# Attention with five instead of four pairs of heads taken for both query halves first, a wider spread of the side work, and residual loads issued ahead of the weight tiles

**Trace summary.** How to read it: one execution, slowest core, us unless ns; L and a number is a source line. 1 busy time by engine, 2 the same in 40 slices (tenths; PEclk the granted TensorE clock), 3 DMA queues, 4 the chain that set the end, 5 groups by cost and what they waited for, 6 DMA issues and landing times.

```text
span 2990.5 us, 42966 instructions; the slowest of 8 cores (2941.8 to 2990.5 us)
## 1 busy us (share of the span) xinstructions
PE 2870.0 (96%) x15194; PEld 1308.7 (44%) x15194; DVE 1344.5 (45%) x1761; ACT 908.2 (30%) x986; POOL 176.5 (6%) x335
## 2 busy tenths in 40 slices
PE   5999898887999999999999999999999999999999
PEld 2444444432444444444444444444444444444444
DVE  5444343364643344436444456334334446334374
ACT  5788899875211111111111110111111111111110
POOL 0000000001111000000000000111000000000000
PEclk9999999988889999999999999999999999999999
DMA  7011311224566455556555568655444446455574
GB/s 168 16 27 27 54 27 30 64 62 94 104 106 88 74 95 96 95 95 146 99 100 102 103 143 197 119 75 77 84 96 95 95 96 145 97 101 101 102 159 135
DMA packets 106491, 283.51 MB, mean 95 GB/s; under 512 B 29104, under 2 KB 46640, under 8 KB 86576
## 3 DMA queue, kind: packets, MB, share of 16 engines
q0 software_dynamic: 47408, 202.20, 38.8%
q1 hardware_dynamic: 58880, 78.55, 8.5%
HBM read 439.63 MB, written 34.73 MB: 159 GB/s over the span
## 4 chain that ended last, share of the span: by engine, by line
PE 88%; DMA 5%; issue 2%; DVE 2%; ACT 2%; SPq 0%; DVEq 0%; POOL 0%; ACTq 0%; POOLq 0%
PE ps_f L1403 55%; PE ps_f L1435 15%; PE ps_f L814 7%; PE ps_f L884 5%; PE ps_f L783 3%; ACT pbuf L949 2%; DMA mat<-bsp 1%; PE ps_f L738 1%; DMA bsp<-btile 1%; PE ps_f L1262 1%; DMA rb<-dend 1%; DMA xr<-xtm 0%; PE ps_f L724 0%; DMA dend<-rden 0%; DMA den<-sO 0%
## 5 line engine op out<-in xcount | busy, mean ns | idle before, releaser
L1403 PE MATMUL ps_f<-mat,wsum 128*128 128x512 bf16 x5760 | 1260.1, 380 | 10.1 <-DVE mat L1647 7.8
L1403 PEld LDWEIGHTS ps_f<-mat,wsum 128*128 128x128 bf16 x5760 | 564.1, 98 | 694.3 <-issue 18.4
L949 ACT ACTIVATE pbuf<-ps_f,cneg 128x1024 bf16<-128x1024 f32 x512 | 548.6, 1115 | 92.7 <-PE ps_f L814 45.6
L1403 PE MATMUL ps_f<-mat,raw 128*128 128x512 bf16 x2304 | 509.0, 379 | 0.0
L1435 PE MATMUL ps_f<-mat,raw 128*128 128x512 bf16 x2048 | 466.3, 393 | 0.8 <-DMA raw<-w 0.8
L814 PE MATMUL ps_f<-pbuf,v_sb 64*128 64x512 bf16 x2048 | 355.7, 386 | 48.5 <-PE ps_f L814 30.9
L1403 PEld LDWEIGHTS ps_f<-mat,raw 128*128 128x128 bf16 x2304 | 225.5, 98 | 271.8
L1435 PEld LDWEIGHTS ps_f<-mat,raw 128*128 128x128 bf16 x2048 | 205.8, 101 | 261.3 <-issue 79.7
L1710 DVE TENSOR_TENSOR c2buf<-ps_f,c2buf 128x512 f32<-128x512 f32 x72 | 49.8, 691 | 509.2 <-PE ps_f L1403 509.2
L1545 ACT ACTIVATE btile<-ps_f,sh_sb 128x512 bf16<-128x512 f32 x64 | 44.0, 688 | 601.1 <-PE ps_f L1403 601.1
L814 PEld LDWEIGHTS ps_f<-pbuf,v_sb 64*128 64x128 bf16 x2048 | 124.0, 94 | 213.3 <-issue 165.1
(11 more groups left out here) (146 smaller groups left out, 1817.6 us busy)
## 6 DMA issues: line engine op xcount, KB each, us to landing
raw<-h POOLq DMA_DIRECT2D x128, 1024.0 KB, 11.2
raw<-w POOLq DMA_DIRECT2D x128, 256.0 KB, 3.7
raw<-w POOLq DMA_DIRECT2D x16, 1024.0 KB, 12.8
bsp<-btile SPq DMA_DIRECT2D x60, 256.0 KB, 12.2
mat<-bsp SPq DMA_DIRECT2D x8, 1920.0 KB, 12.1
xr<-xtm SPq DMA_DIRECT2D x16, 512.0 KB, 7.0
rb<-dend SPq DMA_DIRECT2D x64, 128.0 KB, 3.0
xres<-xst POOLq DMA_DIRECT2D x32, 256.0 KB, 5.6
```

Source lines behind the costliest of these rows:

```text
L949: sc.activation(pbuf[:, (it % NPB) * 1024:(it % NPB + 1) * 1024], ps_f[:, (it % 2) * 1024:(it % 2 + 1) * 1024], AF.Exp, bias=cneg[:, u:u + ...
L1403: ins = t.matmul(dst, wt[:, k * 128:(k + 1) * 128], mat[:, k * 512:(k + 1) * 512], start=(start and k == 0), stop=(k == NP - 1), skip_grou ...
```

**Timings so far.**

| | before |
|---|---|
| time, median of 3 runs | 2975.71 us (2973.86 to 3530.67) |
| profiled execution | 2992.04 us |
| its span, slowest core (core 5) | 2990.5 us |
| spans of the cores | 2941.8 to 2990.5 us |
| PE / DVE / ACT busy on core 5 | 96% / 45% / 30% |
| exponentials (L949) | 512, mean 1115 ns, 548.6 us busy |
| value products (L814) | 2048, mean 386 ns |
| side work products (L884) | 928, mean 376 ns |

**Reference program.**

```python
def _L0_attn_ref(x, wq, bq, wk, bk, wv, bv, wo, bo):
    q = jnp.einsum('bsd,hde->bhse', x, wq) + bq          # k and v likewise
    scores = jax.nn.softmax(jnp.einsum('bhse,bhte->bhst', q, k) * scale, axis=-1)
    att = jnp.einsum('bhst,bhte->bhse', scores, v)
    return att.transpose(0, 2, 1, 3).reshape(b, s, h * e) @ wo.T + bo

def _L0_ffn_ref(x, w1_w, w1_s, w2_w, w2_s, h1_w, h1_s, h2_w, h2_s, w3_w, w3_s):
    h = jax.nn.silu(_tlin(x, w1_w, w1_s)) * _tlin(x, w2_w, w2_s)
    h = jax.nn.gelu(_tlin(h, h1_w, h1_s), approximate=False)
    h = jax.nn.gelu(_tlin(h, h2_w, h2_s), approximate=False)
    return _tlin(h, w3_w, w3_s)

x = x + _L0_attn_ref(_layernorm(x, axis=-1), ...)
x = x + _L0_ffn_ref(_layernorm(x, axis=-1), ...)
```

**Patch.** Five pairs, not four, take both query halves first; the side work of a pair is spread over 60 steps, not 48; the output projection of the first half opens at step 428, not 396, and it waits for the blocks of thirteen, not twelve units. The residual loads 16 to 23 are issued before the wait for the end of attention, and loads 24 to 31 two by two between the first four weight tiles, which now wait also for the last broadcast of reciprocals (`dc`). One load of q weights falls away with the fifth pair, and a figure of the timetable, the gap it assumes when the value products change their direction, goes from 0.27 to 0.3.

```diff
-NBOTH = 4
+NBOTH = 5
-KSTEP = 48
+KSTEP = 60
 OSTART = 32 * (8 + NBOTH) + 12
-TURN = 0.27
+TURN = 0.3
...
-        wloads += [("q4", 4, 2), ("q4", 5, 0), ("q4", 6, 3)]
+        wloads += [("q4", 5, 0), ("q4", 6, 3)]
...
-            return ("q4", j) if w == "q" and h == 1 and 4 <= j <= 6 else (w, j)
+            return ("q4", j) if w == "q" and h == 1 and NBOTH <= j <= 6 else (w, j)
...
                             elif kind == "o":
                                 t.wait_ge(sem["wo"], 16 * 4)
-                                t.wait_ge(sem["ml"], 2 * 24)
+                                t.wait_ge(sem["ml"], 4 * (8 + NBOTH))
...
                         if hf == 0:
+                            for x in range(16, 24):
+                                xres_load(g, x)
                             g.wait_ge(sem["rnd"], 2 * NS)
                             g.wait_ge(sem["ml"], 2 * (NB - 1))
+                            g.wait_ge(sem["dc"], 32 * NB)
                         for q in range(4):
                             wtile(hf, hf * 4 * NP + q)
-                        if hf == 0:
-                            for x in range(16, 32):
-                                xres_load(g, x)
-                        else:
+                            if hf == 0:
+                                xres_load(g, 24 + 2 * q)
+                                xres_load(g, 25 + 2 * q)
+                        if hf == 1:
                             top(pg + 1)
```

**Effect.** Change in run time: -0.89%.

| | before | after |
|---|---|---|
| median time | 2975.71 us | 2949.9 us |
| ratio, 95% interval | | 0.9911 [0.9892, 0.9929] |
| span of the profiled execution, slowest core | 2990.5 us (core 5) | 2948.4 us (core 7) |
| spans of the eight cores | 2941.8 to 2990.5 us | 2936.0 to 2948.4 us |
| start of the last exponential, median of the cores | 711.3 us | 692.9 us |

The kernel is 0.9% faster; the forecast of 2958 us, 17.7 us less than before, had the direction and two thirds of the size. The profile of before overstates the gain: its cores 4 and 5 show a granted clock of 0.81 from about 735 to 895 us (but for a few us lower still near 740) and need 251 us for the feed-forward's first stage, where the other six need 227 to 229.

The account below looks back on a forecast made before the run. TensorE and ScalarE were taken to limit in turns, with work moved from full stretches into slack ones. Gains of 7 + 7 + 10 less 7 gave 17 us: 2958 us, range 2941 to 2979, within 2% at 0.96.

Parts of the forecast that it names:

- First term: In the first 300 steps or so, value products win more often over side work: at most 12 us, 7 taken.
- Second term: Projection starts about 32 steps later, so fewer steps run with idle TensorE at the low clock: at most 10 us, 7 taken.
- Third term: At the end of attention, loads ahead remove the 10 us wait for the first residual tile.
- The 7 us given back: Loss at attention's end: first-half layer norm delays emptying the last block, and residual loads follow the last broadcast; 7 us.
- The strongest way to the other side: Layer norm hangs over by its full 22 us, missed q deadlines stall scores, low clock covers the passage: 2985 us.

**Why the prediction was right in direction and range, and where its terms were off.**

**The main cause is the spread of the side work, and in it one number.** With the side work of a pair put over 60 steps instead of 48 and nothing else changed, the kernel took 0.9936 [0.9911, 0.9961] of the time before; with the assumed gap at a turn changed as well, 0.9925; the full change has 0.9911. Without the spread, five pairs and the new loads together come to 0.9976 [0.9946, 1.0005]. Side work is ranked by its place in its window, and the window decides whether it or the value products go first on TensorE. At 48 steps side work went first so often that ScalarE found its eight buffers full: from 140 to 340 us it waited 18.0 us, in 15 pieces, for value products. At 60 steps it waited 1.8 us, and TensorE did 70 side products fewer there and 70 score and value products more. With the old spread put back into the changed kernel the 18.0 us came back.

**First term, the spread, forecast at 7 us and at most 12: right mechanism, mis-sized.** The wider spread alone is worth 0.75%, about 22 us of 2983.5 us, and one of its two numbers 0.64%, about 19 us. The error lay in the floor. The prediction took 1.14 us a step from the stretch of 480 to 560 us, where ScalarE seemed to set the pace, and let the steps at 1.19 fall no further than that. The stretch of 140 to 340 us now runs 180 exponentials, 1.11 us each: the 1.14 had waits of its own in it, 4.5 us in 80. The 1.19 was low too: it was read from the core with the most steps in that stretch, and the other seven had 159 to 167, up to 1.26 us each. A better guide stood in the waits: 45.6 us of ScalarE waiting for value products over all of attention, of which the change took 21. Even that is not all kept. The median core of the changed kernel is some 21 exponentials ahead of before at 340 us and some 14 at 440 us, since between the two ScalarE waits 11.6 to 15.1 us for scores, where it waited 5.1 to 8.0 before. The last exponential starts 18 us earlier on the median core, 692.9 against 711.3 us. That figure is of one execution each: with the loads alone changed and attention as before, it started at 723 us.

**Second term, five pairs, forecast at 7 us for fewer steps with an idle TensorE at the low clock: not sized by any run.** Five pairs with the loads gave 0.24%, 7 us, with an interval from 1.5 us slower to 16 us faster. Put on top of the wider spread, with the old loads, five pairs move the ratio from 0.9925 to 0.9908, inside both intervals, and averaged over the eight cores the time is 18 us less than before either way. The reason is borne out in part: on the four cores that stood at the low clock for over 30 us before, 20 or 21 exponentials began in that time; on the five such cores after, 13 to 15 in 26 to 30 us. What the low clock costs can be estimated from the kernel before alone: from 640 us on, a step took 1.38 to 1.44 us on those four cores and 1.18 to 1.26 us on the other four, about 10 us over the 50 to 58 steps that were left. When products that nothing reads were added to keep TensorE busy there, the clock stayed at 2.4 GHz on all cores, but a step took 1.34 to 1.39 us and the time became 0.9978 [0.9956, 1.0000] of before.

**Third term, the loads ahead, forecast at 10 us: wrong.** In the kernel before with the new loads alone the ratio is 0.9999 [0.9979, 1.0019], and the changed kernel with the old loads has 0.9908 [0.9875, 0.9942], no worse than with the new ones. The step that failed was to take a wait in the chain as a saving. The wait for the first residual tile did vanish, but loads 24 to 31 now stand behind the last broadcast, and 12.32 and 6.47 us of them are in the chain; the weight tiles come later, and the feed-forward's first stage takes 232 to 236 us instead of 227 to 229. From the last exponential to the first product of the feed-forward's second stage the median core took 269 us before (without the two cores whose clock was granted at 0.81 there) and 268 us with the new loads alone.

**The 7 us given back were for a real thing.** On three cores of the changed kernel the applies of the layer norm hold VectorE about 12 us past the start of the last exponential (698.6 against 686.3 us on core 7); there the first eviction begins 14 us after that exponential, no sooner than before (12 to 16 us), and the early residual tiles cannot be used. On the other five cores it begins after 7 us. Measured as above, from the last exponential to the second stage, the passage took 272 us with the wider spread alone, 274 us with the spread and five pairs under the old loads, and 276 us with the full change. So it grew by up to 7 us, and the new loads did not shorten it; these too are single executions, which cannot settle the size to within a few us.

So the sum of 17 us came out in the range by luck: a term put at a third of its size stood beside one that does not exist. The range, 2941 to 2979 us, also held no change at all. The strongest way to the other side, q items that miss their deadlines and stall scores, is seen in part. From 140 to 340 us ScalarE's waits for scores fell, from between 5.1 and 12.0 us over the cores to between 4.3 and 4.7; from 340 to 440 us they rose as told above, and either part of the change does that: with the spread alone they were 8.0 to 13.8 us, with five pairs and the new loads 10.0 to 15.3. Whether late q items are behind these waits was not shown.

The Trainium skill, in "Perfetto Trace Analysis", section "Optimization Strategy", says that interleaving regimes whose most contended engine differs may improve the time. The trace agrees: the two regimes, TensorE full and then ScalarE setting the pace, were brought nearer by moving work from the first into the second, and side products went from 698 to 628 in the first and from 44 to 134 in the second. The same page, section "Identifying the Most-Contended Engine", says that the busy share of matmuls is a bad measure of TensorE's headroom and recommends MFU, the share of its peak that the products use, and the busy share of weight loads. Here neither busy share could show the gain: from 140 to 340 us matmuls were busy 193.5 us before and after, weight loads 97.1 and 97.8 us, and 12 more steps were done in the second case, since the same number of products was made up of other kinds.

**What to carry to other kernels.**

Where a full engine feeds another through a ring of buffers, look at which of its work goes first, not only at how busy it is: the waits of the fed engine on the ring are a first estimate of what a new order can save (here 45.6 us, of which 21 went). Before counting a wait in a chain as a saving, write down what the earlier transfer pushes back in its queue and whether the engine that uses it is free by then. Take a floor for a step from the duration of its slowest operation and its own waits, not from a stretch that only looks bound by one engine.

**What the runs showed of the hardware that was not expected.**

The granted clock of TensorE differed between cores that ran the same program. In the kernel before, all eight cores fell to 0.50 (1.2 GHz) between 645 and 665 us, each after a stretch with TensorE less busy (core 0: 2.2 us of the 5 from 655 to 660). Cores 0, 1, 5 and 7 stayed there for 33 to 34 us, the other four for 3 to 10 us. The four began their last exponential at 710 to 721 us, the others at 699 to 712. In the kernel after, five cores stood at 0.50 for 26 to 30 us, up to 698 to 705 us, and began the last exponential at 692 to 698 us, the other three at 685 to 688; yet the first product of the feed-forward came at 730 to 739 us on the five and at 730 to 735 on the three. There VectorE and the residual loads, not TensorE, held the path (shown by the chain of core 7, one of the three). That the clock rather than something that goes with it makes the cores differ was not shown.
